# One block for load, scan, queries and narrow keys, with a subtraction moved to GpSimd

## The edit

The stages of load and scan and the blocks of queries and keys are gone, and one block holds their work. The chain of scan and queries uses PSUM banks 0 to 3, the contexts banks 4 to 7 (the second half of the scan's first product borrows these once). Each engine's program is one fixed order in which the pieces of the contexts stand between the pieces of the chain. Of the keys' splitting, the rounding to the high part goes from VectorE to ScalarE, the first subtraction from GpSimd to VectorE, in place, and the last subtraction from VectorE to GpSimd. Key and value results leave PSUM in four pieces instead of two. The addition of h0 to x stands after the signal that hn is ready. The first load of the heads' stacks is issued after the last store of the queries has landed. Several scan buffers share memory.

```diff
-def load_stage(nc, g, d):
...
-def scan_stage(nc, g, d):
...
         quads = QuadBuffers(so, qd, kd, vd, dh)
-        with ExitStack() as keys_ctx:
-            context = ContextRing(Stage(nc, keys_ctx, g.sems, name + "_context"))
-            narrow_queries(nc, g, d, name, qd, scale, context)
-            narrow_keys(nc, g, d, name, kd, vd, dh, quads, context)
+        front(nc, g, d, name, qd, kd, vd, dh, scale, quads)
         heads_out = so.sb("heads_out", [P, TILES, P])
         narrow_heads(nc, g, name, quads, heads_out, dh)
...
+def front(nc, g, d, name, qd, kd, vd, dh, scale, quads):
+    tokens = TILES * P
+    T, B, L = TILES, BATCHES, tokens // BATCHES
     with ExitStack() as ctx:
+        s = Stage(nc, ctx, g.sems, "front")
...
+        cols = s.sb("cols", [P, 6])
+        gamma, beta, conv_b, b_dt, A, skip = (cols[:, i:i + 1] for i in range(6))
+        wq_raw, wq = s.sb("wq_raw", [P, P]), s.sb("wq", [P, P])
+        wk_raw, wk = s.sb("wk_raw", [P, P]), s.sb("wk", [P, P])
+        wv = s.sb("wv", [P, P])
...
+        ps = g.ps
+        chain = ps[:, 0:tokens]
+        whole = KT - 1
+        G = len(GROUPS)
+        SCAN_LOADS, KV_LOADS, Q_LOADS = 2 + 6 + 3 + 3 + 3, 2 + QUADS, 2 + QUADS
...
+        def bank(i):
+            return ps[:, (4 + i) * BANK:(5 + i) * BANK]
         @block.sync
         def _(sp):
+            sp.dma_start(g.x[:, :, :], d["x"].rearrange("b (t p) c -> p (b t) c", p=P)).then_inc(x_loaded, 16)
+            sp.dma_start(wk_raw[:, :], d[name + "_w_k"]).then_inc(kv_loaded, 16)
+            context.load(sp, d, 0)
+            sp.dma_start(wv[:, :], d[name + "_w_v"]).then_inc(kv_loaded, 16)
+            load_ordered_bias(sp, bk, d[name + "_b_k"], kv_loaded)
+            context.load(sp, d, 1)
+            pairs = [(w_in[:, :], d["L0_attn_W_in"]), (w_out[:, :], d["L0_attn_W_out"])]
+            pairs += [(c, column(d["L0_attn_" + n])) for c, n in (
+                (gamma, "gamma"), (beta, "beta"), (conv_b, "conv_b"), (b_dt, "b_dt"), (A, "A"), (skip, "D_skip"))]
+            for dst, src in pairs:
+                sp.dma_start(dst, src).then_inc(loaded, 16)
...
+            sp.dma_start(w_low[:, 64:80], d["L0_attn_W_Bg"]).then_inc(loaded, 16)
+            sp.dma_start(w_low[:, 96:112], d["L0_attn_W_Cg"]).then_inc(loaded, 16)
+            sp.dma_start(wq_raw[:, :], d[name + "_w_q"]).then_inc(q_loaded, 16)
+            load_ordered_bias(sp, bq, d[name + "_b_q"], q_loaded)
+            sp.dma_start(b0_rows[:, :], d[name + "_b_0"].partition_broadcast(P)).then_inc(q_loaded, 16)
+            for b in range(B):
+                k = b % PARTS_HELD
+                if b + 2 < B:
+                    sp.wait_ge(ctx_transposed, (b + 1) * G)
+                    context.load(sp, d, b + 2)
+                sp.wait_ge(value_taken, (b + 1) * G)
+                sp.dma_start(vd[b], values[b % 2][:, :, :, :].rearrange("p t h e -> p (t h e)"))\
+                    .then_inc(v_stored[b % 2], 16)
+                for i, ready in enumerate((high_ready, middle_ready, parts_ready)):
+                    sp.wait_ge(ready, b + 1)
+                    sp.dma_start(kd[i, b], parts[k][:, i, :]).then_inc(k_stored[k], 16)
             for i in range(3):
+                sp.wait_ge(q_parts_ready, i + 1)
+                sp.dma_start(qd[i].rearrange("b p n -> p b n"), q_parts[:, i, :].rearrange("p (b n) -> p b n", b=B))\
+                    .then_inc(q_stored, 16)
+            for k in range(2):
+                sp.wait_ge(v_stored[k], 16 * B // 2)
+            for k in range(PARTS_HELD):
+                sp.wait_ge(k_stored[k], 3 * 16 * B // PARTS_HELD)
+            sp.wait_ge(q_stored, 3 * 16)
+            sp.wait_ge(quads.cleared, 2 * QUADS + 1)
+            quads.load(sp, 0, 0)
+        @block.gpsimd
+        def _(pool):
+            pool.memset(g.ident[:, :], 0.0).then_inc(zeroed, 1)
+            pool.memset(g.identb[:, :], 0.0).then_inc(zeroed, 1)
+            pool.memset(g.causal[:, :], 0.0).then_inc(zeroed, 1)
+            pool.wait_ge(zeroed, 3)
+            for m, done in ((g.ident, ident_made), (g.identb, made)):
+                pool.affine_select(out=m[:, :], in_=m[:, :], compare_op=ALU.not_equal, fill=1.0, base=0,
+                                   pattern=[[-1, P]], channel_multiplier=1).then_inc(done, 1)
...
+                                   channel_multiplier=-1).then_inc(made, 1)
+            pool.memset(quads.zeros[:, :, :, :], 0.0).then_inc(quads.cleared, 1)
+            for b in range(B):
+                k, half = keys[b % 2][:, :], parts[b % PARTS_HELD]
+                pool.wait_ge(middle_ready, b + 1)
+                pool.tensor_tensor(half[:, 2, :], k, half[:, 1, :], ALU.subtract).then_inc(parts_ready, 1)
+                if b < QUADS:
+                    quads.clear(pool, b)
         @block.vector
         def _(dve):
             order = Order(dve, dve_order)
+            def split(b):
+                high, middle = (parts[b % PARTS_HELD][:, i, :] for i in range(2))
+                k = keys[b % 2][:, :]
+                dve.wait_ge(high_ready, b + 1)
+                order.done(dve.tensor_tensor(k, k, high, ALU.subtract))
+                dve.tensor_copy(middle, k).then_inc(middle_ready, 1)
+            dve.wait_ge(x_loaded, 16)
+            norm_vector(dve, order, g.x[:, :, :], tiles(h0), tiles(sq), st, steps, 1)
+            norm_vector(dve, order, tiles(h0), tiles(hn), tiles(sq), st, steps, 2)
             dve.sem_inc(hn_ready, 1)
+            order.done(dve.tensor_tensor(g.x[:, :, :], g.x[:, :, :], tiles(h0), ALU.add))
+            split(0)
+            split(1)
+            dve.wait_ge(xb_ready, 1)
+            dve.wait_ge(loaded, 16 * SCAN_LOADS)
+            order.done(dve.tensor_scalar(xc[:, :], chain, conv[:, 1:2], conv_b, ALU.mult, ALU.add))
+            c3, x3 = xc[:, :].rearrange("p (b l) -> p b l", b=B), chain.rearrange("p (b l) -> p b l", b=B)
+            order.done(dve.scalar_tensor_tensor(out=c3[:, :, 1:L], in0=x3[:, :, 0:L - 1], scalar=conv[:, 0:1],
+                                                in1=c3[:, :, 1:L], op0=ALU.mult, op1=ALU.add))
+            dve.scalar_tensor_tensor(out=c3[:, :, 0:L - 1], in0=x3[:, :, 1:L], scalar=conv[:, 2:3],
+                                     in1=c3[:, :, 0:L - 1], op0=ALU.mult, op1=ALU.add).then_inc(xc_ready, 1)
+            split(2)
+            dve.wait_ge(v_product, 1)
+            dve.tensor_scalar(v[:, :], chain, b_dt, None, ALU.add).then_inc(v_ready, 1)
+            split(3)
+            dve.wait_ge(e_ready, 1)
+            order.done(dve.tensor_scalar(series[:, :], e[:, :], 1.0 / 3, -0.5, ALU.mult, ALU.add))
+            order.done(dve.tensor_scalar(small[:, :], e[:, :], 2.0 ** -7, None, ALU.is_lt))
+            order.done(dve.tensor_tensor(series[:, :], series[:, :], e[:, :], ALU.mult))
+            order.done(dve.scalar_tensor_tensor(out=series[:, :], in0=series[:, :], scalar=1.0, in1=e[:, :],
+                                                op0=ALU.add, op1=ALU.mult))
+            dve.wait_ge(log_ready, 1)
+            order.done(dve.copy_predicated(u[:, :], small[:, :], series[:, :]))
+            dve.scalar_tensor_tensor(out=v[:, :], in0=v[:, :], scalar=0.0, in1=u[:, :], op0=ALU.max,
+                                     op1=ALU.add).then_inc(delta_ready, 1)
+            dve.wait_ge(delta_ready, 1)
+            dve.wait_ge(bm_product, 1)
+            dve.tensor_tensor(e[:, :], v[:, :], chain, ALU.mult).then_inc(bm_taken, 1)
+            dve.wait_ge(bm_taken, 1)
+            order.done(dve.tensor_tensor(e[:, :], e[:, :], xa[:, :], ALU.mult))
+            split(4)
+            dve.wait_ge(dA_ready, 1)
+            for b in range(B):
+                c = slice(b * L, (b + 1) * L)
+                order.done(dve.tensor_tensor_scan(u[:, c], dA[:, c], e[:, c], 0.0, ALU.mult, ALU.add))
+            dve.wait_ge(cm_product, 1)
+            order.done(dve.tensor_tensor(u[:, :], u[:, :], chain, ALU.mult))
+            order.done(dve.scalar_tensor_tensor(out=u[:, :], in0=xa[:, :], scalar=skip, in1=u[:, :],
+                                                op0=ALU.mult, op1=ALU.add))
+            dve.wait_ge(zs_ready, 1)
+            dve.tensor_tensor(u[:, :], u[:, :], zs[:, :], ALU.mult).then_inc(gated_ready, 1)
+            split(5)
+            dve.wait_ge(out_product, 1)
+            order.done(dve.tensor_tensor(g.x[:, :, :], g.x[:, :, :], chain.rearrange("p (t c) -> p t c", c=P), ALU.add))
+            norm_vector(dve, order, g.x[:, :, :], tiles(hq), tiles(sq), st, steps, 3)
+            dve.sem_inc(hq_ready, 1)
+            dve.wait_ge(q_loaded, Q_LOADS * 16)
             order.done(dve.tensor_tensor(g.x[:, :, :], g.x[:, :, :],
                                          b0_rows[:, :].unsqueeze(1).to_broadcast([P, TILES, P]), ALU.add))
+            split(6)
+            split(7)
             dve.wait_ge(q_product, 1)
+            order.done(dve.tensor_scalar(q[:, :], chain, bq[:, 0:1], scale, ALU.add, ALU.mult))
```

(203 more changed lines are left out.)

394 lines of the change are left out of this document (65 added, 329 removed).

## The computation

```python
def _L0_attn_ref(x, gamma, beta, W_in, conv_w, ...):
    xn = (x - mu) * jax.lax.rsqrt(var + EPS) * gamma + beta
    xb, z = jnp.split(xn @ W_in, 2, axis=-1)
    xc = conv(xb, conv_w) + conv_b
    x_act = silu(xc)
    delta = softplus(x_act @ W_xp @ W_dt + b_dt)
    Bm, Cm = x_act @ W_Bg @ W_Bp, x_act @ W_Cg @ W_Cp
    dA, dBx = jnp.exp(delta * A), delta * Bm * x_act
    hs = scan(h = a * h + bx)
    out_ssm = Cm * hs + x_act * D_skip
    return (out_ssm * silu(z)) @ W_out + x

def _L0_xattn_ref(q, k, v, w_q, b_q, w_k, b_k, w_v, b_v, w_0, b_0):
    qh = split_heads(q @ w_q + b_q)
    kh = split_heads(k @ w_k + b_k)
    vh = split_heads(v @ w_v + b_v)
    dists = softmax(qh @ kh.T / sqrt(dk))
    return (dists @ vh) @ w_0 + b_0

x = x + _L0_attn_ref(_layernorm(x), ...)
x = x + _L0_xattn_ref(_layernorm(x), ctx_1024, ctx_1024, ...)
```

## The kernel as it stood

| what | us |
|---|---|
| median of 3 runs (lowest, highest) | 3566.59 (3562.88, 3567.06) |
| the profiled execution's own time | 3567.82 |
| its span on the core | 3566.1 |
| busy PE, PE weight load | 3074.4, 2310.3 |
| busy VectorE, ScalarE, GpSimd | 2387.9, 1973.7, 451.3 |
| HBM traffic by q1 (packets of data) | 74.36 MB, 8.2% of 16 engines |

### Profiler output for the unedited kernel

One profiled execution on the slowest core, in us unless ns is written; L12 is line 12 of the kernel. 1 busy time (PEld: TensorE's weight loads), 2 busy tenths in 40 slices (PEclk: granted clock), 3 DMA queues, 4 the chain that ended last, 5 costly groups with the idle time before them and its releaser, 6 DMA issues. The chain is left out here.

```text
span 3566.1 us, 64390 instructions
## 1 busy us (share of the span) xinstructions
PE 3074.4 (86%) x20932; PEld 2310.3 (65%) x20932; DVE 2387.9 (67%) x4303; ACT 1973.7 (55%) x4239; POOL 451.3 (13%) x560
## 2 busy tenths in 40 slices
PE   3459999999368868976589999999999999999995
PEld 1333333333135534543579999999989999999995
DVE  5458888888147656654367777777767767777775
ACT  3236777777247635652255655655656555555653
POOL 0230000000023313310021010110101101111100
PEclk8779999999679988898689999999999999999997
DMA  0262111121400000000100000000000000000000
GB/s 15 76 235 53 49 49 49 48 50 33 26 16 1 0 22 1 0 6 3 43 10 0 10 0 10 1 0 10 0 11 1 0 10 0 1 0 1 1 0 14
DMA packets 149005, 76.21 MB, mean 21 GB/s; under 512 B 101026, under 2 KB 139580, under 8 KB 148860
## 3 DMA queue, kind: packets, MB, share of 16 engines
q1 hardware_dynamic: 148860, 74.36, 8.2%
HBM read 52.77 MB, written 21.17 MB: 21 GB/s over the span
## 5 line engine op out<-in xcount | busy, mean ns | idle before, releaser
L892 DVE TENSOR_TENSOR L_xattn_heads_plo<-banks,L_xattn_heads_phi 128x512 fp32r<-128x512 f32 (+1 forms) x1024 | 555.1, 584 | 325.5 <-ACT L_xattn_heads_phi L829 325.4
L829 ACT ACTIVATE L_xattn_heads_phi<-banks 128x512 fp32r<-128x512 f32 (+1 forms) x1024 | 471.5, 520 | 278.2 <-PE banks L723 277.8
L905 DVE TENSOR_REDUCE L_xattn_heads_peak<-banks 128x1 f32<-128x1024 f32 (+1 forms) x512 | 482.5, 982 | 102.6 <-PE banks L705 102.6
L1498 DVE TENSOR_REDUCE L_xattn_heads_peaks<-banks 128x1 f32<-128x802 f32 x512 | 493.0, 988 | 86.6 <-PE banks L1365 82.9
L1479 ACT ACTIVATE L_xattn_heads_probsT<-banks 128x512 f32<-128x512 f32 (+1 forms) x832 | 433.7, 599 | 171.5 <-PE banks L1414 171.5
L748 PE MATMUL banks<-L_xattn_heads_phi,L_xattn_heads_khi 128*128 128x256 f32 (+1 forms) x1664 | 509.0, 306 | 0.0
L853 ACT ACTIVATE L_xattn_heads_probs<-banks,L_xattn_heads_shift 128x1024 f32<-128x1024 f32 (+1 forms) x512 | 472.9, 936 | 35.2 <-DVE L_xattn_heads_shift L913 34.4
L723 PE MATMUL banks<-ident,L_xattn_heads_probs 128*128 128x128 f32 (+1 forms) x3328 | 476.0, 275 | 2.8 <-DVE L_xattn_heads_plo L892 2.8
L750 PE MATMUL banks<-L_xattn_heads_phi,L_xattn_heads_klo 128*128 128x256 f32 (+1 forms) x1664 | 468.4, 281 | 0.0
L749 PE MATMUL banks<-L_xattn_heads_plo,L_xattn_heads_khi 128*128 128x256 f32 (+1 forms) x1664 | 467.9, 281 | 0.0
L703 PE MATMUL banks<-L_xattn_heads_chi,L_xattn_heads_qhi 128*128 128x512 f32 (+1 forms) x1024 | 366.4, 358 | 19.2 <-DVE L_xattn_heads_clo L898 11.2
(11 more groups left out here) (375 smaller groups left out, 4653.8 us busy)
## 6 DMA issues: line engine op xcount, KB each, us to landing
L_xattn_keys<-L_xattn_kv_parts SPq DMA_DIRECT2D x24, 400.2 KB, 5.4
L_xattn_kstack<-L_xattn_keys SPq DMA_DIRECT2D x64, 150.1 KB
L_xattn_values<-L_xattn_kv_values SPq DMA_DIRECT2D x8, 936.0 KB, 7.0
L_xattn_values<-L_xattn_values SPq DMA_DIRECT2D x32, 234.0 KB
L_xattn_kstack<-L_xattn_keys SPq DMA_DIRECT2D x64, 100.1 KB
L_xattn_context_raw<-in_ctx_dram SPq DMA_DIRECT2D x8, 768.0 KB
L_xattn_heads_raw<-in_ctx_dram SPq DMA_DIRECT2D x8, 768.0 KB
L_xattn_kstack<-L_xattn_keys SPq DMA_DIRECT2D x64, 50.0 KB
```

The lines of the kernel that those rows point to most:

```text
L829: act.activation(turned_into(phi, k, q, j), turned_group(turned[j], j), ACT.Copy)\
L892: dve.tensor_tensor(turned_into(plo, k, q, j), turned_group(turned[j], j), turned_into(phi, k, q, j), ALU.subtract).then_inc(plo_ready, 1)
L905: ins = dve.tensor_reduce(peak[:, q, i:i + 1], score[:, c0:c1], AX.X, ALU.max)
L1498: dve.tensor_reduce(peaks[parity][:, 2 * q + i, c % 2:c % 2 + 1], half[c % 2][:, :, 0:WINDOW_KEYS], AX.XY, ALU.max).then_inc(chunk_taken, 1)
```

## Forecast, written ahead of the run

No engine was taken as full: one chain of operations with waits at every handover bounds the early stretch. First product near 182 us instead of 256, nothing later changed: 3566.6 - 74 gives about 3493 us, between 3466 and 3526.

## On the chip

Run time went down by 1.6%.

The changed kernel takes 3509.87 us (median of 4 runs, 3504.84 to 3512.13), the kernel before, timed beside it, 3566.52 us (4 runs, 3562.88 to 3567.06): a ratio of 0.9841 [0.9824, 0.9858], or 56.7 us less. The forecast was 3493 us, between 3466 and 3526. The profiled spans are 3509.1 and 3566.1 us.

A forecast was written before the change was run, and what follows sets the result against it.

The forecast's parts named there:

- most of the 114 us between the last query part and the first product would go: Between 142.6 and 256.24 us: moving the contexts' work under the chain of scan and queries removes most of this stretch.
- The chain loses 7 us: Scan and queries: boundaries after load and scan go, and the 2.3 us addition of h0 moves beside the transposes; about 7 us.
- It gains 30 us from the contexts: Chain of scan and queries: splits, waits, handovers and GpSimd's interference lengthen it by about 30 us, ending near 166 us.
- two waits of 6 us: Chain: splits of contexts 3 and 4 wait for ScalarE to take the keys, some 6 us each.
- five or six handovers of 2: Chain: context products and copies queue ahead of chain products and activations at five or six handovers, about 2 us each.
- two or three slowdowns of 2.9 beside GpSimd: Last subtraction of the keys' splitting, now on GpSimd, slows VectorE beside it, about 2.9 us in two or three places.
- From the last query part to the first product 15.6 us: Before the heads: store lands (about 3 us), stack load issues (9.6) and lands (3 more); first product near 182 us.
- nothing later changes: After the heads' first product: later stages keep their times, so the whole 74 us reaches the program's end.
- The rival that was named: Fixed orders make chain and contexts run one after the other, exposed stack load adds 14 us: about 3580 us; slower 0.03.

## Afterwards

### Why the prediction was right, and where it was wrong

**The main cause of the outcome.** The kernel became 56.7 us faster because the heads' first product comes 74.6 us sooner (181.62 us instead of 256.24), of which later stages give some 17 back. With the changed kernel's contexts put behind the chain again, all else kept, the first product came at 224.29 us and the kernel took 3551.06 us instead of 3509.87. So 43 of the 74.6 us are the overlap of the contexts' work with the chain of scan and queries; the other 32 come with the joining of the blocks and the rest of the change. They are mostly two things. The 17 us between the chain's end and the first split of the keys are gone: 9 of them were the wait for the keys' weights and bias, which are now loaded at the start, and 8 the first context's work on PE and ScalarE, which even in that run lies under the chain's last operations. And each context takes 8.4 us instead of 10.1, for which no run separates the causes. (The times of 3551.06 and 3509.87 us are of two series; as ratios to the kernel before, each beside its own, they are 0.9941 and 0.9841.)

**What held.** The forecast said that most of the 114 us between the last query part and the first product would go, that the chain would grow from 142.6 to about 166 us, and that the first product would come near 182. The chain ended at 162.5 and the product came at 181.62. Its terms, one by one:

- *The chain loses 7 us.* With the contexts behind it, it ended at 136.7 us, 6 sooner.
- *It gains 30 us from the contexts.* It gained 26 (162.5 - 136.7). The listed costs, two waits of 6 us, five or six handovers of 2 and two or three slowdowns of 2.9 beside GpSimd, come to 28 to 33 us without the splits' own time. Against the run with the contexts behind the chain, operation by operation of VectorE, the handovers cost 6 us, the two splits in the softplus and ahead of the scan 6.3 and 3.7 with their own 2.8 in them, and GpSimd 9.6. These two splits had waits of 8.71 and 1.00 us for ScalarE's keys; the longer one stands where the chain waits 5.20 us for ScalarE in any case.
- *GpSimd's subtraction costs VectorE 2.9 us in two or three places.* It was three places, dearer than thought where GpSimd's clears followed on the subtraction: a comparison took 7.52 us instead of 1.23, a scan 8.40 instead of 5.77, a cast 3.69 instead of 0.99. The first two lengthened the chain by 6.3 and 2.6 us; the cast ran in a wait for PE's product (8.75 us without contexts between), and a cast of the queries behind it took 1.89 us instead of 1.23. With the subtraction back on VectorE, the first product came at 179.07 us, 2.5 sooner than in the changed kernel but only 0.8 sooner than in another run of the same early code. So that part of the change saved nothing; a loss is not shown clearly.
- *From the last query part to the first product 15.6 us.* It took 19.1. The store landed and the load was issued from 3.4 us behind the chain's end on, and issuing took 9.6, both as forecast; from the last issue to the first product it took 6.1 us, where 3 were reckoned. The chain was 3.5 us shorter than forecast and this end 3.5 us longer, so that 182 came out so exactly is luck; the terms themselves were near.

**What failed: "nothing later changes".** That step carried the 74 us to the end of the program unchanged. About 57 arrived; two stages took longer.

- *The heads loop lost 9 us to its code's position.* The joining put 36 more ScalarE instructions ahead of that loop, whose body of 278 instructions was not touched. ScalarE then waited at each branch back for its instructions, the five steps over one took 21.6 to 21.8 us instead of 19.93, and the loop 623.8 us instead of 615.0. Two runs show the cause: 40 more small activations ahead of the loop in the changed kernel brought it back to 615.3 us and the kernel to 3499.99 us (ratio 0.9796 [0.9783, 0.9809] to the kernel before, against 0.9841 [0.9824, 0.9858] without them); 36 of them in the kernel before brought its loop to 626.5 us and made it slower by a factor of 1.0037 [1.0025, 1.0049].
- *The first layer of the local attention took 8 us more, with TensorE at a lower clock.* The granted clock over a step was 0.89 in the changed kernel, against 0.94 and 1.00 by turns before, and a step took 30.7 us instead of 29.0 on average. It did not follow the code's position: with the activations added, each kernel had its own pattern again, and the other two variants of the changed kernel had the slow pattern in this layer too. But a layer isn't bound to one pattern: with the contexts behind the chain the second layer ran in the fast one (266.3 us), where the kernel before and the changed one ran in the slow one (275.7 and 274.9). Each kernel left one trace, and times of one kernel differ by 7 to 15 us from run to run (the changed kernel 3504.84 to 3512.13, the same with the subtraction back 3496.57 to 3512.03). So that the change causes this loss is not shown, and what tips the pattern stays open.

The cross heads took 4 us more, and the part from the first layer's MLP to the second local layer 2.4 less. For the 4 us no cause was found: the kernel before with its 36 activations had them too (1735.4 against 1731.1), so they don't need the change's early part.

**The rival that was named**, chain and contexts one after the other, about 3580 us, was wrong as a forecast and also in its price. The run that did just that took 3551.06 us, 21 less than the kernel before beside it (3572.27), since the joining brings the first product forward by 32 us all told, where the rival had only counted 14 us more for an exposed stack load; the end with that load took 5 us more (20.5 instead of 15.7).

### What to carry to other kernels

When stages are joined, price the two gains apart: what a stage's start costs until its first operation on the busy engine (here 17 us at one boundary, 9 of them a wait for loads), and the engines' work that can run under a chain full of waits; then put the chain's own growth against it, split by split, from durations of the same operations. Before claiming that later stages are unchanged, look at loops behind the change whose body is some hundreds of instructions long (278 here): moving the code by some dozens of instructions cost or gave 9 us, and the count of instruction packets on the profile's page (64 against 90) shows it at a glance. And work put on GpSimd isn't free for VectorE: eight subtractions taken off VectorE saved nothing on the way to the heads. Before a few us are put down to an edit, compare two traces of the same code: the first product moved by 1.8 us here without any.

### What the runs showed of the hardware

- A jump back to a loop's head on ScalarE cost 1.6 to 1.9 us in a step of 19.93 when its 278 instructions stood 36 places further on in the changed kernel (1.6 to 3.5 when 36 activations were put into the kernel before), and nothing measurable when they stood 76 places further on. The trace names PE as the releaser of these waits in one place and "issue" in another; the packets of the queue that fetches instructions are the surer sign.
- A VectorE comparison that met GpSimd's subtraction and two clears ended 1.1 us after the last of them: 7.52 us for 1.23 us of work. The Trainium skill, "SBUF — State Buffer", section "Who interferes with whom", states that VectorE in its two-port modes and GpSimd contend for one pair of ports, which the first to issue holds for its whole instruction while the other blocks fully. The trace agrees for this operation, which started 1.1 us into the subtraction and ended behind the clears; the scan was stretched by 2.6 us beside a subtraction of 3.33.
- One and the same loop of local attention ran for a whole layer in either of two rhythms, 58.0 us or 61.5 us in two steps, with the granted clock falling to 1.2 GHz once for 3.4 us in two steps or for 6.8 us in each. The second layer of the changed kernel and of the kernel before both ran in the slower one; with the contexts behind the chain the first layer ran in the slower and the second in the faster.
